# Six unread bf16 products per batch in the node stage of convolution 2, ahead of the turn of the next aggregate

## What was changed

Per batch PE makes six matmuls of 512 columns in bf16, with the identity and a part of the weight tile as operands, into PSUM banks 2 and 3. Nothing reads their results. They stand after the products by W1 and before the turn of the next batch. The wait for the statistics of the batch before is moved ahead of them, since they write the same banks. A constant is renamed; the old one was not used.

```diff
-LAG = 2
+FILL = 6
...
                         last.then_inc(s_u, 1)
+                        wait_for(pe, s_bst, 2 * i + k)
+                        pe.nop(nofuse=True)
+                        for n in range(FILL):
+                            nc.tensor.matmul(PS[:, 2 + n % 2, :], ident_h[:, :], w_parts[:, 0, 0:512],
+                                             start=True, stop=True)
                         if not (isinstance(i, int) and (i, k) == (BP - 1, 1)):
                             turn_z(*after(i, k))
-                        wait_for(pe, s_bst, 2 * i + k)
                         pe.wait_ge(s_uc, 2 * i + k + 1)
                         pe.nop(nofuse=True)
```

## What the kernel has to compute

```python
def _L1_gnn_ref(x, edge_index, W1, b1, W2, b2, gamma, beta):
    src, dst = (edge_index[0], edge_index[1])
    agg = jax.ops.segment_sum(x[src], dst, num_segments=N_NODES)
    h = x + agg
    h = jax.nn.relu(h @ W1 + b1) @ W2 + b2
    mean = jnp.mean(h, axis=0)
    var = jnp.var(h, axis=0)
    h = (h - mean) * jax.lax.rsqrt(var + BN_EPS) * gamma + beta
    return jax.nn.relu(h)
...
x = _layernorm(x + _L1_gnn_ref(x, edge_index, L1_gnn_W1, ...), axis=-1)
```

## Where the time went without the edit

| quantity | before |
|---|---|
| median of three runs | 13282.75 us (13278.18 to 13290.25) |
| profiled execution, time | 13270.91 us |
| profiled execution, span | 13269.2 us |
| instructions | 116821 |
| PE busy | 5033.1 us (38%) |
| DVE busy | 3541.9 us (27%) |
| ACT busy | 1660.3 us (13%) |
| POOL busy | 9473.0 us (71%) |

### Profiler output for the unedited kernel

How to read it: one execution, slowest core, us unless ns; L and a number is a source line. 1 busy time by engine, 2 the same in 40 slices (tenths; PEclk the granted TensorE clock), 3 DMA queues, 4 the chain that set the end, 5 groups by cost and what they waited for, 6 DMA issues and landing times. The chain is left out here.

```text
span 13269.2 us, 116821 instructions
## 1 busy us (share of the span) xinstructions
PE 5033.1 (38%) x28365; PEld 4319.5 (33%) x28365; DVE 3541.9 (27%) x4593; ACT 1660.3 (13%) x4543; POOL 9473.0 (71%) x9976
## 2 busy tenths in 40 slices
PE   2222223111113111111822222275556567565563
PEld 2222223111112111111511111165555555555553
DVE  3333333111113111111511111143333332333334
ACT  0000001000001000000500000050000124000010
POOL 6777777777776777777277777747777765777776
PEclk5555555555555555555755555588788888787876
DMA  3222222222222222222422222287777778777774
GB/s 85 65 65 65 65 65 53 64 65 65 65 65 57 63 65 65 65 65 64 167 63 65 65 64 65 65 310 219 218 218 220 217 224 297 219 220 217 219 219 137
DMA packets 1033427, 1638.86 MB, mean 124 GB/s; under 512 B 273671, under 2 KB 736169, under 8 KB 1033289
## 3 DMA queue, kind: packets, MB, share of 16 engines
q0 software_dynamic: 418944, 941.80, 28.2%
q1 hardware_dynamic: 611127, 692.50, 15.1%
q10 hardware_dynamic: 3218, 3.20, 0.1%
HBM read 1105.96 MB, written 530.65 MB: 123 GB/s over the span
## 5 line engine op out<-in xcount | busy, mean ns | idle before, releaser
L452 POOL DMA_INDIRECT arena<-knot_table,idx_now x3126 | 2958.9, 947 | 1134.4 <-issue 1057.9
L1213 DVE TENSOR_TENSOR_SCAN scanned<-keep,scanned,PS 128x512 f32<-128x512 bf16 x1170 | 1494.1, 1277 | 6327.4 <-PE PS L868 6295.6
L868 PE MATMUL PS<-ident,plain_rows 128*128 128x128 f32 x3136 | 851.7, 427 | 5977.3 <-DMA plain_rows<-x_table,idx_now 1607.8
L868 PEld LDWEIGHTS PS<-ident,plain_rows 128*128 128x128 f32 x3136 | 560.6, 217 | 6235.9 <-issue 6235.7
L874 PE MATMUL PS<-ident,arena 128*128 128x128 f32 x12544 | 2075.5, 343 | 1218.8 <-DVE arena L1196 1218.8
L874 PEld LDWEIGHTS PS<-ident,arena 128*128 128x128 f32 x12544 | 2012.5, 256 | 1270.4 <-issue 1270.4
L452 POOL DMA_INDIRECT plain_rows<-rel_table,idx_now x1563 | 1477.8, 946 | 685.5 <-issue 631.9
L452 POOL DMA_INDIRECT plain_rows<-h_table,idx_now x1563 | 1494.4, 956 | 511.5 <-issue 444.9
L452 POOL DMA_INDIRECT plain_rows<-in_x_dram,idx_now x1563 | 1480.4, 947 | 521.5 <-issue 442.6
L452 POOL DMA_INDIRECT plain_rows<-x_table,idx_now x1563 | 1476.2, 944 | 516.0 <-issue 444.6
L1196 DVE TENSOR_TENSOR arena<-arena,PS 128x512 f32<-128x512 f32 x1568 | 971.8, 681 | 2574.7 <-DMA arena<-knot_table,idx_now 2574.7
(11 more groups left out here) (153 smaller groups left out, 2593.1 us busy)
## 6 DMA issues: line engine op xcount, KB each, us to landing
scanned_rows<-turned_rows SPq DMA_DIRECT2D x1176, 256.0 KB, 2.1
knot_table<-arena SPq DMA_DIRECT2D x196, 800.0 KB, 4.5
keep<-keep_sum SPq DMA_DIRECT2D x1568, 64.0 KB
rel_table<-arena SPq DMA_DIRECT2D x98, 512.0 KB, 3.2
keep<-keep_max SPq DMA_DIRECT2D x784, 64.0 KB
arena<-knot_table,idx_now POOLq DMA_INDIRECT x3126
plain_rows<-in_x_dram,idx_now POOLq DMA_INDIRECT x1563
plain_rows<-h_table,idx_now POOLq DMA_INDIRECT x1563
```

The costliest lines, as they stand in the source:

```text
L452: pool.indirect_dma_start(into[:, t * width:(t + 1) * width], None, tables[c], bass.IndirectOffsetOnAxis(ap=idx_now[:, k, h, j:j + 1].bitc ...
L868: last = nc.tensor.transpose(turn_ps[k][:, j * P:(j + 1) * P], v[:, j, :], ident[:, :])
L1213: V.tensor_tensor_scan(scanned[:, k, :], keep[:, k, :], turn_ps[k], init, *ops).then_inc(s_scanned[k], 1)
```

## A guess before measuring

PE and DVE in turn were taken to bound the node stage, with POOL's gathers as floor; 13 times (11.3 - 8.7), about 34 us, cut to about 18 us for cold clock, gave 13265 us, range 13249 to 13285 us.

## On the chip

The edit hardly moved the run time (-0.25%).

The changed kernel takes 13249.56 us (13247.98 to 13254.9), against 13284.46 us (13278.18 to 13290.25) for the kernel before: 34.9 us less, ratio 0.9975, 95% interval 0.9966 to 0.9983. The profiled execution took 13249.56 us, with a span of 13247.8 us.

A forecast was written before the change was run, and what follows sets the result against it.

The forecast's parts named there:

- Products that cost nothing: Node stage: six unread products, estimated at 1.3 us at full clock, end before the mended aggregate comes, so they cost nothing.
- What TensorE waits for: Node stage: PE and DVE take turns; PE waits 20.0 us for the aggregate that DVE mends.
- The clock in the stage: Node stage: the full clock was expected to hold over most of the stage after one or two batches.
- The period: Node stage, per batch: about 11.3 us before, not far under 8.7 us after, since POOL makes seven gathers 1.24 us apart.
- The loss to the cold clock: Node stage: a cold start and clock falls in the sparse W2 products cut the gain from about 34 to about 18 us.
- full gain: Node stage: 13 periods, each going from 11.3 to 8.7 us, about 34 us in all.
- The way to the other side: Node stage: the clock stays low, the fill takes about 2.6 us, the turn starts 1.4 us late in 13 batches: 13301 us.

## Review

### Why the prediction was right, and where its size was off

**The main cause.** The unread products keep TensorE at its full clock in the node stage of convolution 2, and TensorE's turn and two products by W2 are on the path there, in turn with VectorE. They take 8.21 us in a batch at the lower level and 4.45 us in one at the upper. The mean granted clock over 100 us of the stage goes from 0.57 to 0.89, the period of a batch from 11.3 to 9.3 us on average, and the kernel's time from 13284.46 to 13249.56 us. With the wait for the statistics moved and the products left out, the kernel took 13282.5 us at a clock of 0.57, so the order of the waits is not the cause. With two products it took 13262.57 us at 0.71, and with six of a quarter of the columns 13268.08 us at 0.73.

**Products that cost nothing: right at full clock.** The prediction said that the products end before VectorE has mended the next aggregate. At full clock six last 1.47 us, and TensorE still idles 1.2 to 2.2 us behind them. They were estimated at 1.3 us from the 0.96 us of the turn, by columns and passes; no row shows how many passes the turn takes, so that estimate can't be followed from its row. In three of the periods in which the clock was low the turn began 0.4 to 0.7 us after the mended aggregate, against 0.15 us otherwise, so the products cost about 1.2 us in all. Even twelve, 2.75 us at full clock, left the time at 13251.27 us; where the clock was low for a part of them the turn began 1.1 to 1.5 us after the mended aggregate, in four batches.

**What TensorE waits for: right.** It is VectorE and not the gather. Before, the last gather of a batch started 9.4 to 11.8 us ahead of the mending from the fourth batch on, where 2.4 us suffice in the first. The aggregate was long there while VectorE still waited for the products of the batch before.

**The clock in the stage: right.** The prediction expected the full clock over most of the stage after one or two batches. From 6312 to 6438 us, 30 of 42 windows of 3 us show 1.00.

**The period: right in size, not for the reason given.** It was put at no less than about 8.7 us by the spacing of the gathers, against 11.3 us before. Of the thirteen periods seven are now 8.48 to 8.98 us and three 9.28 to 9.33 us; the last, 6.41 us, has no aggregate to mend. But with six products the gathers do not hold the period: from the sixth to the eleventh batch the last gather starts 4.3 to 4.7 us ahead of the mending, more than the 2.4 us that suffice. TensorE and VectorE, in turn, set it; that the gathers' pace lies so near to theirs is luck for the forecast. With twelve the gathers landed just in time (2.4 to 2.9 us, in the first ten batches), and the period was still 8.6 to 9.3 us.

**The loss to the cold clock: the term that was mis-sized.** The prediction put the full gain at 34 us and took off nearly half, to 18 us, for a cold start and for falls of the clock in the sparse products by W2; no row gave the size of that loss. Measured: 34.9 us less in all, of which the profiles place 29.9 us in this stage (175.83 us before, 145.96 us now, from the first gather to the last statistics). Of these, 26.2 us are in the thirteen periods (146.5 us before, 120.3 us now), so the loss was about 8 us where 16 had been taken off. Of four falls of the clock, the two that began in products by W2 made a period long, 12.75 us (near 6325 us) and 12.24 us (near 6400 us), together 7.6 us above 8.7 us each. The other two, near 6376 and 6424 us, began in products by W1, and the clock was back before the turn of the same period: those periods are 9.28 and 8.80 us. Where a loss to the cold start was feared there was a gain: from the first gather to the first statistics the stage takes 25.64 us in place of 29.33, as the second turn, behind the first unread products, already ran at full clock (0.96 us). The sum of thirteen periods has no term for these 3.7 us. Some 5 us of the total are not placed by these two profiles; with the kernel in which only the wait was moved in place of the one before, the stage is 32.05 us shorter, and one profile's stage is known to some 2 us only.

The time lies 0.56 us inside the low end of the range, 13249 us, and a gain of over 0.2% (the ratio is 0.9975) is the outcome that was given a chance of 0.24, against 0.72 for a time within 0.2%. The mechanism was right; that the range still held the time is luck.

**The way to the other side: did not happen.** Had the clock stayed low, the products would have delayed the turn by 1.4 us in 13 batches, said the prediction. By its own rows it is rather 1.8 us: 3.25 us of products by W1 from 6449.27 us on and 2.6 us of unread ones end at 6455.12 us, and the turn began at 6453.35 us. After the low stretch from 6400 us on the clock was back while the products ran: the five that the trace has there took 1.48 us, and the turn began 0.5 us after the mended aggregate.

TensorE's rhythm before the change is what the Trainium skill describes in "TensorE: Matmul & The Clock Gate", section "HAM oscillation — how this bites in real kernels": a wait in each turn of a loop throttles the clock again, and the next turn starts cold. The trace agrees: before, a 3 us window with 1.62 us of work was followed by one at a mean clock of 0.56. The wait in the Trainium skill's example is a longer one, for a DMA; here TensorE stood idle for 0.8 to 1.9 us ahead of each turn from the third batch on. A wait is not the whole of it here: twelve products left nearly no gap, and the clock still fell to 0.50.

### What to carry to other kernels

Where TensorE is on the path in short bursts, read its granted clock in windows of a few microseconds: a row in which it is at 1.00 and half idle, followed by one near 0.50, suggests that idle time is paid for twice. Unread products that fit into the wait and end before its end can hold the clock; count them from a warm row of the trace, and stop where more of them gain nothing (here six: with twelve the period at full clock was the same, 8.6 to 9.3 us, the clock still fell, and the longer products then held back the turn). The gain came from TensorE being on the path; no run here tries the products where it is not.

### What the runs showed of the hardware

The full clock is not held by a busy TensorE alone. With twelve products every 3 us window from 6363 to 6378 us has 2.93 or 3.00 us of work, the next 2.47, the one from 6381 to 6384 again 3.00, and then the clock is 0.50 for a window in which TensorE was busy for all of it. What set off this fall stays open; no run here tells it.

A record of the granted clock is not always the clock at which instructions ran. In the first 2300 us of the changed kernel the profile states 0.99, and 0.51 in the kernel before, where the two do the same work. Busy time and the costliest group of matmuls are the same. And the turn of seven tiles, which takes 1.73 us at 0.50 and 0.96 us at 1.00 in the stage of the change, takes 1.73 us in the first convolution, where the record says 1.00. Two windows of the changed kernel, a turn in the second of them, and the group of lines in the first:

```profile
0.00:2300.00 2300.00, 632.50 (x3645) 0.99 0.26 66
...
2029.00:2200.00 171.00, 77.13 (x327) 1.00 0.21 48
```

```profile
2038.02 1.73 PE L984 MATMUL PS<-ident,arena 128*128 128x128 f32 x7 [2.53 <-DVE arena L1294]
```

```profile
L868 PE MATMUL PS<-ident,plain_rows 128*128 128x128 f32 x832 | 226.0, 427 | 1563.4 <-DMA plain_rows<-in_x_dram,idx_now 1459.4 <-DMA plain_rows<-h_table,idx_now 104.0
```

The kernel before, in the first window:

```profile
0.00:2300.00 2300.00, 631.87 (x3645) 0.51 0.26 66
```

```profile
L868 PE MATMUL PS<-ident,plain_rows 128*128 128x128 f32 x832 | 225.7, 426 | 1562.6 <-DMA plain_rows<-in_x_dram,idx_now 1458.0 <-DMA plain_rows<-h_table,idx_now 104.6
```

The Trainium skill warns of this in "TensorE: Matmul & The Clock Gate", section "Seeing it yourself": the clock's events in a trace have been observed to be unreliable and should be cross-checked. The rows agree: 427 and 426 ns per matmul, and 1.73 us for the turn. In the node stage the clock and the durations do go together (1.73 us for the turn at 0.50, 0.96 us at 1.00), so the readings above stand.
